# Splitting half of the expert weights behind attention, with fixed experts for the first eight slots

### Which function is being tuned?

```python
x = x + tanh(g_xattn) * attention(layernorm(x), ctx, mask)     # x: (4, 512, 256), ctx: (4, 64, 256)
probs = softmax(layernorm(x) @ w_gate + b_gate)                # 8 experts
h = relu(x_flat @ W1[e] + b1[e])                               # W1: (8, 256, 1024)
y = h @ W2[e] + b2[e]                                          # W2: (8, 1024, 256)
x = x + tanh(g_ffn) * y[argmax(probs)] * max(probs)
```

### What does the change do?

The weight chunks of experts 0 to 3 are split beside the 16 attention tiles, half a chunk in each. The chunks of experts 4 to 7 are split as 16 "late" pieces (W1 or W2 of one chunk) in the routing and in the expert stage: ScalarE makes the high part, VectorE the low part of both W1 and W2. Slots 0 to 7 belong to experts 0 to 7 without a register; tokens beyond an expert's first 128 go to slots 8 to 22. The row of the mask is no longer loaded as a broadcast to all partitions but made from its column by a product with ones; the key product is made in halves of 128 key rows; the statistics of tiles 4 to 7 move one step ahead.

```diff
-SPLIT_AT = (3, 10)
+SPLIT_AT = (2, 10)
+EARLY = CHUNKS // 2
+LATE = {-1: (4, 5), 0: (6, 7), 1: (8, 9), 2: (10,), 3: (11, 12), 4: (13, 14), 5: (15,)}
...
# loads
-            sp.dma_start(c32_sb[:, :], c32).then_inc(ctx_loaded, 16)
-            sp.dma_start(mrow_i[:, :], mask_row.partition_broadcast(P)).then_inc(mrow_loaded, 16)
             sp.dma_start(mcol_i[:, :], mask_col).then_inc(mcol_loaded, 16)
+            sp.dma_start(c32_sb[:, :], c32).then_inc(c32_loaded, 16)
...
# GpSimd, per tile t
-                split_low(t, t % 2)
+                if t % 2 == 0:
+                    split_low(t // 2, t // 2 % 2)
...
# ScalarE
+            def late_high(n):
+                t, layer = EARLY + n // 2, n % 2
+                act.wait_ge([w1_loaded, w2_loaded][layer], (t + 1) * 16)
+                if n < 2:
+                    act.wait_ge([w1_lo_made, w2_lo_made][layer], EARLY)
+                else:
+                    act.wait_ge(low_late[layer], n // 2)
+                nc.scalar.activation(w_part(t, t % 2, 2 * layer), w_raw(t, t % 2, layer), ACT.Copy, scale=WSC
+                                     ).then_inc(high_late[layer], 1)
...
                 if tile(i - 1):
-                    split_high(i - 1, 1 - odd)
+                    t = (i - 1) // 2
+                    if i % 2:
+                        split_w1_high(t, t % 2)
+                    else:
+                        split_w2_high(t, t % 2)
...
             pipeline1(step, before)
+            late_high(0)
             act.wait_ge(lshift_ready, 1)
             nc.scalar.activation(r_b[:, :, :], r_b[:, :, :], ACT.Exp).then_inc(lexp_ready, 1)
             load_sqrt()
+            for n in range(1, 4):
+                late_high(n)
...
             def step3(a, odd):
+                if a in LATE:
+                    for n in LATE[a]:
+                        if n != 5:
+                            late_high(n)
...
+                if a == -1:
+                    late_high(5)
...
# VectorE
+            def late_low(n):
+                t, layer = EARLY + n // 2, n % 2
+                dve.wait_ge(high_late[layer], n // 2 + 1)
+                nc.vector.scalar_tensor_tensor(w_part(t, t % 2, 2 * layer + 1), w_raw(t, t % 2, layer), WSC,
+                                               w_part(t, t % 2, 2 * layer), ALU.mult, ALU.subtract
+                                               ).then_inc(low_late[layer], 1)
...
-                if tile(i - 2) and not (isinstance(i, int) and i == TILES + 1):
-                    split_w2_low(i - 2, odd)
+                if 0 <= i - 3 < TILES - 2 and i % 2:
+                    t = (i - 3) // 2
+                    split_w2_low(t, t % 2)
...
+                if i == -1:
+                    statistics(range(TPB, 2 * TPB), x_loaded[1])
...
# routing, VectorE
+            split_w2_low(EARLY - 1, 1)
+            late_low(0)
+            link(route, nc.vector.tensor_scalar(prob[:, :], r_u[:, :], float(E), float(P), ALU.add, ALU.mult))
             dve.wait_ge(rank_made, 1)
...
+            link(route, nc.vector.scalar_tensor_tensor(base[:, :], base[:, :], -float(E + 1),
+                                                       c32_sb[:, C_EM8:C_EM8 + E], ALU.add, ALU.subtract))
+            link(route, nc.vector.scalar_tensor_tensor(r_a[:, :, :], ps_rank[:, 0:TILES, :], float(P),
+                                                       by_expert(base[:, :]), ALU.is_ge, ALU.mult))
...
+            link(route, nc.vector.tensor_tensor(pos[:, :], pos[:, :], prob[:, :], ALU.add))
...
-            split_w2_low(TILES - 1, (TILES - 1) % 2)
...
+            late_low(1)
+            late_low(2)
...
# expert stage, VectorE
+                for n in LATE.get(a, ()):
+                    late_low(n)
...
             def before3(a):
...
+                    late_low(3)
                 if a == 0:
...
# TensorE
+            for r in range(2):
+                mm = pe.matmul(ps_pv[:, r * P:(r + 1) * P], ones, diagonal[:, r, :], start=True, stop=True)
+            mm.then_inc(mask_spread, 1)
...
+            make_keys(0)
...
+                if i == -1:
+                    make_keys(1)
...
-            expert_of = {n: load_expert(n) for n in range(2)}
+            expert_of = {n: n for n in range(E)}
...
+                    if EARLY // 2 <= a + 1 < E:
+                        pe.wait_ge(low_late[0], 2 * (a + 2) - EARLY)
```

More of the change, by code:

```diff
@@ L73, with flamingo_block @@
 H_END = H_IOTA + P
-def flamingo_block(nc, x, ctx, mask_row, mask_col, gates, wq, wk, wv, wo, bias_cols, b_o,
+def flamingo_block(nc, x, ctx, mask_col, gates, wq, wk, wv, wo, bias_cols, b_o,
                    w_gate, b_gate, w1, w2, b12, c32, c16, out):
@@ L142, in flamingo_block @@
         k_t = rows[:, 0:2 * D].rearrange("p (c b k) -> p c b k", c=DC, b=B)
-        y_rows = rows[:, D:2 * D]
         share = sb("share", [P, B])
         n_keys = sb("n_keys", [P, B])
+        own = sb("own", [P, B])
         inv_keys = sb("inv_keys", [P, B])
@@ L151, in flamingo_block @@
         bo_sb = early[:, D:2 * D]
-        mrow = early[:, 3 * D:4 * D].rearrange("p (b k) -> p b k", b=B)
+        ones = early[:, 3 * D:3 * D + P]
         xn = sb("xn", [P, D])
@@ L156, in flamingo_block @@
         q_t = sb("q_t", [P, DC, P])
-        masked = xc[:, :].rearrange("p (b k) -> p b k", b=B)
         row_max = sb("row_max", [P, HEADS])
@@ L160, in flamingo_block @@
         attn = sb("attn", [P, D])
-        mrow_i = attn[:, :].bitcast(I32)
         attn_t = sb("attn_t", [P, DC, P])
         x1_now = sb("x1_now", [P, D])
+        y_rows = x1_now
         mixer = attn_t
@@ L244, in flamingo_block @@
         ctx_loaded = sem("ctx_loaded")
-        mrow_loaded = sem("mrow_loaded")
+        ones_ready = sem("ones_ready")
+        diagonal_ready = sem("diagonal_ready")
+        mask_spread = sem("mask_spread")
         mcol_loaded = sem("mcol_loaded")
+        c32_loaded = sem("c32_loaded")
         gates_loaded = sem("gates_loaded")
@@ L265, in flamingo_block @@
         w1_lo_made = sem("w1_lo_made")
+        high_late = [sem("w1_high_late"), sem("w2_high_late")]
+        low_late = [sem("w1_low_late"), sem("w2_low_late")]
         w2_hi_made = sem("w2_hi_made")
@@ L513, in _ @@
                     add_bias(t + 2)
-                split_low(t, t % 2)
+                if t % 2 == 0:
+                    split_low(t // 2, t // 2 % 2)
                 for n in range(2):
                     if t in range(SPLIT_AT[n], SPLIT_AT[n] + 6):
-                        pool.wait_ge(w1_lo_made, t + 1)
+                        pool.wait_ge(xb_ready, min(t + 3, TILES))
+                        pool.wait_ge(w1_lo_made, t // 2 + 1)
                         split_biases(n, t - SPLIT_AT[n])
                         pool.wait_ge(b12_step, 6 * n + t - SPLIT_AT[n] + 1)
-            pool.wait_ge(w1_lo_made, CHUNKS)
+            pool.wait_ge(w1_lo_made, EARLY)
             last_row = pool.to_reg(N - 1)
@@ L580, in keys_to_sbuf @@
                 act.wait_ge(keys_ready, 1)
+                act.wait_ge(k_made, 2)
                 for c in range(DC):
@@ L598, in values, with split_w1_high @@
                 ins.then_inc(v_ready, 1)
-            def split_high(t, odd):
+            def split_w1_high(t, odd):
                 act.wait_ge(w1_loaded, (t + 1) * 16)
@@ L607, in split_high, with split_w2_high @@
                 nc.scalar.activation(w_part(t, odd, 0), w_raw(t, odd, 0), ACT.Copy).then_inc(w1_hi_made, 1)
+            def split_w2_high(t, odd):
                 wait_past(act, w2_lo_made, t)
@@ L716, in _ @@
             nc.vector.memset(warm, 0.0).then_inc(warm_zeroed, 1)
+            nc.vector.memset(ones, 1.0).then_inc(ones_ready, 1)
             nc.vector.memset(onehot[:, TILES, :], 0.0).then_inc(prep, 1)
             steps[prep] += 1
[L720 to L725, removed]
             dve.wait_ge(mcol_loaded, 16)
@@ L729, in _, with by_key @@
             dve.wait_ge(mcol_ready, 1)
[L730 to L740, removed]
+            dve.wait_ge(c32_loaded, 16)
+            def by_key(v):
+                return v.rearrange("p (r i) -> p r i", r=2).unsqueeze(3).to_broadcast([P, 2, 2, KEYS])
+            nc.vector.tensor_tensor(
+                diagonal.rearrange("p r (i k) -> p r i k", i=2), by_key(mcol[:, :]),
+                ident.rearrange("p (i k) -> p i k", i=2).unsqueeze(1).to_broadcast([P, 2, 2, KEYS]), ALU.mult
+            ).then_inc(diagonal_ready, 1)
+            link(prep, nc.vector.tensor_tensor(own[:, :], mcol[:, :], c32_sb[:, C_HALF:C_HALF + B], ALU.mult))
+            dve.wait_ge(diagonal_ready, 1)
+            dve.wait_ge(mask_spread, 1)
+            mask = ps_pv[:, 0:D].rearrange("p (b k) -> p b k", b=B)
+            link(prep, nc.vector.tensor_reduce(n_keys[:, :], mask, AX.X, ALU.add))
+            link(prep, nc.vector.reciprocal(inv_keys[:, :], n_keys[:, :]))
+            link(prep, nc.vector.tensor_tensor(share[:, :], own[:, :], inv_keys[:, :], ALU.mult))
+            link(prep, nc.vector.scalar_tensor_tensor(
```

(63 more changed lines are left out.)

### What does the profiler show before the change?

How to read it: one execution, slowest core, us unless ns; L and a number is a source line. 1 busy time by engine, 2 the same in 40 slices (tenths; PEclk the granted TensorE clock), 3 DMA queues, 4 the chain that set the end, 5 groups by cost and what they waited for, 6 DMA issues and landing times.

```text
span 311.6 us, 7956 instructions
## 1 busy us (share of the span) xinstructions
PE 281.6 (90%) x2800; PEld 244.0 (78%) x2800; DVE 229.2 (74%) x535; ACT 187.5 (60%) x447; POOL 131.1 (42%) x152
## 2 busy tenths in 40 slices
PE   8688598899999999999758899999999999999990
PEld 3556476788888998877434889999999999999980
DVE  1469647899999999986794877777777777777630
ACT  2066557999998899899601554554645545556420
POOL 3004205556877876789524022332423424323121
PEclk9699689999999999999897999999999999999997
DMA  6956042345564057640003002011111110111000
GB/s 183 319 190 219 3 151 84 123 132 194 171 211 157 17 161 234 226 150 17 20 0 84 2 19 53 25 58 36 53 47 36 43 54 29 45 44 53 15 2 0
DMA packets 20196, 28.51 MB, mean 91 GB/s; under 512 B 2733, under 2 KB 16815, under 8 KB 20160
## 3 DMA queue, kind: packets, MB, share of 16 engines
q1 hardware_dynamic: 17104, 22.10, 22.0%
q0 software_dynamic: 2240, 5.12, 5.8%
q10 hardware_dynamic: 816, 0.79, 0.8%
HBM read 23.80 MB, written 5.11 MB: 93 GB/s over the span
## 4 chain that ended last, share of the span: by engine, by line
PE 54%; POOL 12%; DVE 12%; ACT 9%; issue 6%; DMA 3%; SPq 1%; POOLq 0%; DVEq 0%; ACTq 0%
PE ps L1286 6%; PE ps L1288 6%; PE ps L1287 6%; PE ps L1259 6%; PE ps L1260 6%; PE ps L1262 6%; POOL weights_odd L505 4%; POOL weights_even L505 3%; PE ps L1049 2%; DMA mcol_i<-mask_col 2%; PE ps L1115 2%; POOL stage L497 2%; PE ps L1238 2%; DMA x_rows<-x_now 1%; PE ps L1125 1%
## 5 line engine op out<-in xcount | busy, mean ns | idle before, releaser
L685 ACT ACTIVATE w_qo<-ps,stage 128x128 f32<-128x128 f32 x184 | 52.3, 372 | 16.2 <-PE ps L1262 16.2
L542 POOL DMA_INDIRECT out<-weights_even,idx_out x23 | 23.4, 1016 | 91.3 <-DVE weights_even L1016 91.3
L1259 PE MATMUL ps<-xt_pair,weights_even 128*128 128x128 f16 x184 | 40.3, 219 | 1.2 <-DVE xt_pair L992 1.2
L1260 PE MATMUL ps<-xt_pair,weights_even 128*128 128x128 f16 x184 | 40.3, 219 | 0.0
L1259 PE MATMUL ps<-xt_pair,weights_odd 128*128 128x128 f16 x184 | 40.3, 219 | 0.0
L1260 PE MATMUL ps<-xt_pair,weights_odd 128*128 128x128 f16 x184 | 40.3, 219 | 0.0
L1262 PE MATMUL ps<-xt_pair,weights_even 128*128 128x128 f16 x184 | 40.3, 219 | 0.0
L1262 PE MATMUL ps<-xt_pair,weights_odd 128*128 128x128 f16 x184 | 40.3, 219 | 0.0
L973 DVE CAST work_a<-w_qo 128x512 f16<-128x512 f32 x46 | 19.7, 427 | 24.6 <-DVE stats L981 14.7
L975 DVE TENSOR_TENSOR work_c<-w_qo,work_a 128x512 f16<-128x512 f32 x46 | 32.3, 702 | 1.6
L505 POOL TENSOR_TENSOR weights_even<-weights_odd,weights_even 128x256 f16<-128x256 f32 x32 | 22.5, 734 | 23.4 <-ACT weights_even L607 23.4
(11 more groups left out here) (187 smaller groups left out, 795.9 us busy)
## 6 DMA issues: line engine op xcount, KB each, us to landing
weights_odd<-w SPq DMA_DIRECT2D x16, 512.0 KB, 4.3
weights_even<-w SPq DMA_DIRECT2D x16, 512.0 KB, 4.4
x_rows<-x_now SPq DMA_DIRECT2D x16, 128.0 KB, 1.7
stage<-x SPq DMA_DIRECT2D x3, 512.0 KB, 7.6
stage<-x SPq DMA_DIRECT2D x2, 256.0 KB, 6.5
stage<-x_rows,idx_in POOLq DMA_INDIRECT x23, 3.1
out<-weights_even,idx_out POOLq DMA_INDIRECT x23, 2.5
work_a<-ctx ACTq DMA_DIRECT2D x1, 256.0 KB, 2.7
```

The source lines that it names most:

```text
L542: pool.indirect_dma_start(out, bass.IndirectOffsetOnAxis(ap=idx_out[:, a:a + 1], axis=0), y_rows[:, :], None, bounds_check=last_row, oob_i ...
L685: ins = nc.scalar.activation(h_full[:, cols], ps_h[1 - odd][:, cols], ACT.Relu, bias=b1_slots[:, f, bass.ds(a + 1, 1)])
L1259: pe.matmul(o, w_hi, x_hi[:, c, :], start=(c == 0), stop=False)
L1260: pe.matmul(o, w_hi, x_lo[:, c, :], start=False, stop=False)
```

### How long did it take before?

| what | before |
|---|---|
| time, median of 3 | 311.83 us |
| profiled execution: its own time / span | 313.67 us / 311.6 us |
| busy, share of the span: TensorE / VectorE / ScalarE / GpSimd | 90% / 74% / 60% / 42% |
| mean granted TensorE clock | 0.960 |
| chain that ended last, shares: TensorE / GpSimd / VectorE / ScalarE | 54% / 12% / 12% / 9% |
| first scores of the attention stage | 19.7 us |
| last row block of attention | 147.5 us |
| routing indices ready | 161.3 us |
| first product of the expert stage | 171.4 us |
| slots between 190 and 251 us | 11, so 5.55 us each |

### What was predicted before the run?

It took three engines as nearly full in attention, where TensorE's waits could shrink, and TensorE as the expert stage's limit. Terms -10 - 1.5 + 2 + 2.5 + 4 = -3 us; forecast 308.5 us, range 302 to 315.

### What happened to the run time?

Slower: a run takes 2.1% more time than it did.

The changed kernel takes 318.50 us, the median of 4 runs (317.73 to 319.48); the kernel before took 311.88 us (311.77 to 312.66) beside it. The ratio is 1.0208 (95% interval 1.0175 to 1.0241): slower by 2.1%. The spans of the two profiled executions are 317.7 and 311.6 us, 6.1 us apart.

A forecast was written before the change was run, and what follows sets the result against it.

The forecast's parts named there:

- Six slots of the expert stage: Expert stage: two splits need 2.3 us against 1.5 us free on VectorE; four slots overrun, about 4 us lost with waits.
- Attention: Attention stage: of TensorE's 0.9 us of waits a tile, 0.6 us comes back, about 10 us gained over 16 tiles.
- The head: Head: keys in halves and the mask made by TensorE without the large broadcast load gain 1.5 us.
- Routing: Routing: two splits ahead of the ranks and three small VectorE steps, less one split gone, cost net about 2 us.
- The wait for `gate_p`: Before the first output product: two splits stand ahead of gate_p, for which that product waits, costing 2.5 us.
- The way to a slower kernel, 316 us: Attention bound by TensorE's own work, only some 3 us back; late splits cost 9 us; chance of slower 0.24.

### Why was the prediction wrong?

The forecast was 308.5 us (its sum gives 308.8) with a range of 302 to 315 us, on the sum of a gain in attention and in the head and smaller losses in the routing and the expert stage. Measured were 318.5 us against 311.9 us. The main cause of the outcome is the order of the late splits on ScalarE: with its late high parts merely moved from ahead of the ReLUs to behind them, the kernel took 310.2 us, 1.1% below the kernel before (ratio 0.9889, 0.9808 to 0.9970), while the changed kernel is 2.1% above it.

- **Six slots of the expert stage: the step that failed.** The prediction said that VectorE has some 1.5 us free in a slot, that two splits need 2.3 us, and that four slots thus overrun by 0.8 us or more, about 4 us in all. Measured were 12.9 us over six slots (46.8 against 33.9 us between the output rows of slots 0 and 6). The step compared VectorE's work with the slot's length. It did not follow the order: a high part on ScalarE waits for the low part made at the end of VectorE's step, the ReLUs stand behind that high part, and VectorE's next step needs the ReLUs. A slot of the kernel before takes 5.65 us by its output rows (the prediction counted 5.55). In this ring a slot took 7.8 us where ScalarE waited for one low part and 8.9 us where it waited for two, and VectorE idled for 1.1 to 2.2 us of it. With the high parts behind the ReLUs the same work took 38.4 us over the six slots, 4.6 us over the kernel before: close to the 4 us, which was a fair price for the work alone. That a queue serves in order is also what the Trainium skill states in "PSUM — Partial Sum Buffer", section "Engine vs sequencer instructions", for ScalarE, VectorE and GpSimd ("strict FIFO"). The trace agrees: the products of a slot were done at 187.2 us, and their ReLUs started at 189.40 us, behind a high part that had waited for its low part.
- **Attention: right in kind, too large.** The forecast took 0.6 us a tile, 10 us over 16 tiles, from TensorE's waits of 0.9 us a tile. Those waits counted twice the time in which a weight load and its product wait for the same copy: 9.0 us in place of 11.3 us between 40 and 130 us, and a good part of them while the pipeline filled. The waits fell to 4.9 us and the tiles took 5.9 us less over 15. Of these 3.6 us lie in the first three tiles; in the steady run it is 0.3 us a tile. There TensorE is busy for 10.00 us of 10 in every window from 50 to 130 us: its own work was the next limit. With the splits put back beside attention the tiles took 7.09 us on average, as before, so the gain belongs to the splits.
- **The head: right in kind, too small.** Forecast 1.5 us; the first scores came 4.2 us earlier and the first finished rows 6.0 us. The key product went from 3.75 us to two parts of 1.13 and 1.16 us, partly because the granted clock from 8 to 16 us went from 0.64 to 1.00. With all splits put back beside attention, and this head kept, the first finished rows came 5.2 us earlier and the kernel took 310.0 us, 1.25% below the kernel before (0.9803 to 0.9948). What the mask, the half keys and the earlier statistics each give was not separated.
- **Routing: somewhat too large, and not by its terms.** Forecast 2 us, as 2.3 us for two splits and 0.2 to 0.3 us for each of three new steps, less 1.13 us for a split that goes. From the last rows of attention to the routing indices it takes 15.5 in place of 13.7 us, 1.8 us more; from the indices to the first expert product it takes 0.7 us less; so 1.1 us in all. With the splits beside attention the first part was 0.9 us longer than before, so some 0.9 us each belong to the splits and to the new steps. The 2.3 us of splits cost less than themselves, as VectorE had waited 0.70 us for the ranks there.
- **The wait for `gate_p`: about as forecast.** Forecast 2.5 us; from the first expert product (171.42 before, 160.65 after) to the first output product it takes 11.3 in place of 8.1 us, 3.2 us more. TensorE idled 2.7 us there, the granted clock fell to 0.50, and the first output product took some 5.5 us in place of 2.9 us. In the changed kernel the clock costs almost nothing more, as VectorE's row before the output rows ends at 177.3 us and the product at 177.5 us. With the high parts behind the ReLUs and, besides, two of the late low parts moved from ahead of `gate_p` to behind it, the kernel took 308.8 us (ratio 0.9841, 0.9764 to 0.9919), and the first output rows came 1.5 us earlier than without that second move.
- **The way to a slower kernel, 316 us, that the prediction held in reserve** had attention bound by TensorE's own work, with 3 us back, and 9 us lost by the late splits. The first half is what the steady run of tiles shows. The second half was too small: some 12.9 us went in the slots and 3.9 us between the routing indices and the first output rows.

All terms but the one for the slots add up to -7.0 us in the forecast and to -6.8 us in the traces (6.1 us less the 12.9 us of the slots). That agreement is luck: attention was taken some 4 us too large and the head some 4.5 us too small.

Taken by themselves, the late splits brought nothing that can be measured. Compare the kernel with its high parts behind the ReLUs and the one with all splits beside attention, 310.2 and 310.0 us, which can't be told apart. In their traces the first is 6.9 us ahead at the end of attention. It loses 0.9 us in the routing, 2.8 us from the indices to the first output rows and 4.8 us in the six slots, gains 0.7 us in the rest, and ends 0.9 us behind. With the two low parts behind `gate_p` as well, 308.8 us, it may be some 1 us better than with no late splits at all; the single times overlap (307.4 to 309.7 and 308.9 to 310.5 us). What all three have over the kernel before is the faster head.

### What carries over to other kernels?

Before work is moved onto an engine that looks 27% idle, as VectorE did in the expert stage of the kernel before (busy for 14.58 of 20 us), write down the order of every queue that it touches and follow the waits around: if A's last instruction of a step releases B's first, and B's later ones release A's next step, the step takes the sum of the round and not the larger load. Put work that nobody waits for yet behind the work that someone waits for, on each engine of the round. A stretch in which no engine is full, as TensorE with 31.3, VectorE with 29.2 and ScalarE with 23.1 of 40 us here, is a reason to look for such a ring, even where the profile names no releaser. And when waits are added up, the weight loads and the products of one engine must not both be counted for the same gap.

### What did the runs show of the hardware?

The price of one split on VectorE was not one number. In attention of the kernel before, with GpSimd making the low parts of W1, it took 1.70 us (mean of 8 between 60 and 120 us); in the routing of the changed kernel, with GpSimd idle, 1.22 us. The stage is not the reason: in attention of the changed kernel the low parts of W2 fall where GpSimd is idle, and six of seven took 1.21 to 1.22 us; the seventh, at 126.86 us, ran beside GpSimd for part of its time and took 1.41 us. Of the 15 in the kernel before all ran beside GpSimd, and 14 took 1.48 to 1.71 us; the one at 57.92 us took 1.22 us even so. So work of GpSimd beside it goes with the higher price, though not each time; GpSimd alone was not varied. That the half-speed level can cost nothing was new to me: the first output product took 5.5 us at a granted clock of 0.50, in place of 2.9 us at 1.00 (2.4 GHz). It held VectorE up by only 0.2 us in the changed kernel, where VectorE was late itself, but by 1.4 us with the high parts behind the ReLUs, where VectorE came to it sooner. The Trainium skill, "TensorE: Matmul & The Clock Gate", Part 1, says that "the default state is throttled, and activity releases the throttle"; the windows agree in this, 0.50 after the idle stretch and 1.00 again from 178 us, once TensorE had worked through the product.
